# Layer norm in the FFN's PSUM bank, an earlier load of a row's first FFN tile, and transposes three slots behind the scores with ScalarE's copies of them ahead of the exponential

### Which function is being tuned?

```python
x = x + attn(layernorm(x), W_in, b_in, W_out, b_out)      # x: [8, 1024, 256] f32
x = x + ffn(layernorm(x), w_gate, w_up, w_down)

def attn(x, W_in, b_in, W_out, b_out):                   # 16 heads of 64, causal
    proj = x @ W_in.T + b_in                             # q, k, v
    q, k = rope(q, sin, cos), rope(k, sin, cos)
    att = einsum('bhqd,bhkd->bhqk', q, k) / sqrt(64)
    att = softmax(where(tril, att, -inf), axis=-1)
    y = einsum('bhqk,bhkd->bhqd', att, v)                # -> [b, t, 1024]
    return y @ W_out.T + b_out

def fp4_linear(x, w):      # blocks of 16 along the last axis, values of a 4-bit float grid
    return einsum('bsk,nk->bsn', fp4_quant_dequant(x), fp4_quant_dequant(w))

def ffn(x, w_gate, w_up, w_down):                        # 256 -> 704 -> 256
    h = silu(fp4_linear(x, w_gate)) * fp4_linear(x, w_up)
    return fp4_linear(h, w_down)
```

### What does the change do?

- LAG goes from 2 to 3: the transposes of unit u, and ScalarE's copies of them, stand in slot u + 3. On TensorE the transposes come ahead of the product with the values, where they came behind it; on ScalarE the copies come ahead of the exponential and of the FFN's parts, where they came behind both.
- The FFN tile's first transpose moves one slot later (XT_SLOT 3 to 4), and the first gate and up products with it (4 and 6 to 5 and 7); the second half stays at 8 and 10.
- The layer norm of the next row goes through bank 7, the FFN's, in slots 14 to 17, between the FFN's up product and its transposes of h; statistics and normalising move to slots 8 to 12. Bank 6 no longer has it as a user. The first FFN or weight piece that follows in bank 7 waits for it.
- SyncE's order changes: the loads for the layer norm come ahead of the first placing of the rotated queries and keys, both table loads ahead of the second, and the load of the next FFN's first tile ahead of the last placing.

```diff
--- before.py
+++ after.py
@@ -58,7 +58,7 @@
 UNITS = 2 * 4 * 2 * 2
 SLOTS = UNITS + 4
 HEAD = SLOTS + 1 - UNITS
-LAG = 2
+LAG = 3
 NP_BUF = 3
 PV_SLOT, Y_SLOT = 7, 8
 STAT_W = 3 * FF // BLK + 9
@@ -99,7 +99,7 @@
 PT_SLOT = [8, 0, 4, 0]
 
 
-XT_SLOT, GU_SLOT, HT_SLOT, DN_SLOT = 3, (4, 6, 8, 10), (15, 16), 17
+XT_SLOT, GU_SLOT, HT_SLOT, DN_SLOT = 4, (5, 7, 8, 10), (15, 16), 17
 FFN0 = (3, 19)
 FFN0_TAIL = (0, 1, 2, 3)
 TAIL_SLOTS = DN_SLOT + 4
@@ -140,21 +140,20 @@
 
 
 LN_CHUNKS = NT // 2
-LN_STAT, LN_NORM = (7, 9, 13, 15), (8, 10, 14, 16)
-LN_SLOT = (10, 12, 17, 18)
+LN_STAT, LN_NORM = (8, 9, 10, 11), (9, 10, 11, 12)
+LN_SLOT = (14, 15, 16, 17)
 BIAS_SLOT = (10, 12, 14, 16)
 PROJ_SLOT = (25, 29, 33, SLOTS)
 
 
 BANK6 = {}
-for _last in (False, True):
-    _users = [(PV_SLOT + 4 * k, 0, "pv", k) for k in range(NBLOCK)]
-    _users += [(at, 1, "v", k) for k, at in enumerate(V_SLOT)]
-    _users += [(at, 2, "ln", k) for k, at in enumerate(LN_SLOT) if _last]
-    _users += [(at, 3, "proj", k) for k, at in enumerate(PROJ_SLOT)]
-    _users.sort()
-    for _before, _user in zip([(0, 0, None, 0)] + _users, _users):
-        BANK6[(_last, *_user[2:])] = _before[2:]
+_users = [(PV_SLOT + 4 * k, 0, "pv", k) for k in range(NBLOCK)]
+_users += [(at, 1, "v", k) for k, at in enumerate(V_SLOT)]
+_users += [(at, 2, "proj", k) for k, at in enumerate(PROJ_SLOT)]
+_users.sort()
+for _before, _user in zip([(0, 0, None, 0)] + _users, _users):
+    BANK6[_user[2:]] = _before[2:]
+
 
 
 def seq_program(nc, x, win, wout, bqk, bv, bout, wg, wu, wd, cos, sin, ident, maskb, out):
@@ -463,13 +462,11 @@
 
         def bank6_free(eng, s, kind, k):
 
-            before, at = BANK6[(s.last, kind, k)]
+            before, at = BANK6[(kind, k)]
             if before == "pv":
                 eng.wait_ge(y_lo, NBLOCK * s.n + at + 1)
             elif before == "v":
                 eng.wait_ge(v_ok, 4 * s.n + at + 1)
-            elif before == "ln":
-                eng.wait_ge(ln_lo, LN_CHUNKS * (s.b + 1) + at + 1)
             elif before == "proj":
                 eng.wait_ge(proj_add, 4 * (s.n + 1) + at + 1)
             else:
@@ -581,33 +578,26 @@
 
             def one(s, following):
                 if s.last:
-                    sp.wait_ge(rope_mul, 4 * s.qkv(1) + 2)
-                    settle(sp)
-                    for k in range(2):
-                        ln_load((s.b + 1) % B, k)
+                    for half in range(2):
+                        sp.wait_ge(rope_mul, 4 * s.qkv(1) + 2 * half + 2)
+                        settle(sp)
+                        for k in (2 * half, 2 * half + 1):
+                            ln_load((s.b + 1) % B, k)
                 place(s.qkv(1), 1, 0)
-                if s.last:
-                    sp.wait_ge(rope_mul, 4 * s.qkv(1) + 4)
-                    settle(sp)
-                    for k in range(2, LN_CHUNKS):
-                        ln_load((s.b + 1) % B, k)
                 sp.wait_ge(qk_mm, 4 * s.qkv(1) + 4)
                 settle(sp)
                 w_in_load(0, (s.g + 1) % G)
                 if s.last:
-                    sp.wait_ge(ln_tr, LN_CHUNKS * (s.b + 1) + 2)
-                    settle(sp)
-                    table_load(0)
+                    for half in range(2):
+                        sp.wait_ge(ln_tr, LN_CHUNKS * (s.b + 1) + 2 * half + 2)
+                        settle(sp)
+                        table_load(half)
                 place(s.qkv(1), 1, 1)
                 if s.weights:
                     fw_start(2 * s.g + 1)
                 sp.wait_ge(v_mm, 4 * s.n + 4)
                 settle(sp)
                 w_v_load((s.g + 1) % G)
-                if s.last:
-                    sp.wait_ge(ln_tr, LN_CHUNKS * (s.b + 2))
-                    settle(sp)
-                    table_load(1)
                 place(s.qkv(0), 0, 0)
                 sp.wait_ge(qk_mm, 4 * s.qkv(0) + 4)
                 settle(sp)
@@ -618,13 +608,13 @@
                         ffn_load(s.b - 1, 2 * s.g + 2, 0)
                 if s.last:
                     mid_store(s, 0)
+                    sp.wait_ge(mid_out[0], 16 * (s.b + 1))
+                    settle(sp)
+                    ffn_load(s.b, 0, 0)
                 place(s.qkv(0), 0, 1)
                 if s.last:
                     for c in (1, 2):
                         mid_store(s, c)
-                    sp.wait_ge(mid_out[0], 16 * (s.b + 1))
-                    settle(sp)
-                    ffn_load(s.b, 0, 0)
                 if s.ffn:
                     ffn_store(s.b - 1, 2 * s.g + 1, 1, s.nf)
                     if not s.last:
@@ -720,8 +710,14 @@
                 if slot in V_SLOT:
                     v_piece(s, V_SLOT.index(slot))
                 if s.last and slot in LN_SLOT:
-                    bank6_free(pe, s, "ln", LN_SLOT.index(slot))
-                    ln_piece(s.b + 1, LN_SLOT.index(slot), filler)
+                    k = LN_SLOT.index(slot)
+                    if k > 0:
+                        pe.wait_ge(ln_lo, LN_CHUNKS * (s.b + 1) + k)
+                    elif s.ffn:
+                        pe.wait_ge(signals[0].up, 2 * (s.nf + 1))
+                    else:
+                        pe.wait_ge(fw_lo, FW_ROUND[2 * s.g + 1])
+                    ln_piece(s.b + 1, k, ps[:, 7, :])
 
             def proj(s, slot):
                 if slot in PROJ_SLOT:
@@ -843,6 +839,8 @@
                     if r < FW_ROUND[u + 1]:
                         if at == 0:
                             pe.wait_ge(fw_q, u + 1)
+                            if s.last and m == 1:
+                                pe.wait_ge(ln_lo, LN_CHUNKS * (s.b + 2))
                         if r > 0:
                             pe.wait_ge(fw_lo, r)
                         for j in range(4 if at == 0 else 2):
@@ -853,10 +851,12 @@
                 if s.weights:
                     fw(s, slot)
                 if s.ffn:
+                    if s.last and slot == FFN0[0] + HT_SLOT[0]:
+                        pe.wait_ge(ln_lo, LN_CHUNKS * (s.b + 2))
                     for m in range(2):
                         ffn_piece(streams[m], s.nf, slot - FFN0[m])
 
-            steps(pe, (scores, pv, transposes, ffn, fill, proj))
+            steps(pe, (scores, transposes, pv, ffn, fill, proj))
             for j in range(2):
                 for slot in range(-1, TAIL_SLOTS):
                     for k, stream in enumerate(tail):
@@ -899,7 +899,7 @@
                 if slot in V_SLOT:
                     v_part(s, V_SLOT.index(slot))
                 if s.last and slot in LN_SLOT:
-                    ln_part(s.b + 1, LN_SLOT.index(slot), filler)
+                    ln_part(s.b + 1, LN_SLOT.index(slot), ps[:, 7, :])
 
             def exp(s, u):
                 if u >= UNITS:
@@ -1000,7 +1000,7 @@
                     for m in range(2):
                         ffn_piece(streams[m], s.nf, slot - FFN0[m])
 
-            steps(act, (y_part, exp, ffn, pt_copies, fill))
+            steps(act, (y_part, pt_copies, exp, ffn, fill))
             for j in range(2):
                 for slot in range(-1, TAIL_SLOTS):
                     for k, stream in enumerate(tail):
```

### Where does the old version spend its time?

One profiled execution on the slowest core, in us unless ns is written; L12 is line 12 of the kernel. 1 busy time (PEld: TensorE's weight loads), 2 busy tenths in 40 slices (PEclk: granted clock), 3 DMA queues, 4 the chain that ended last, 5 costly groups with the idle time before them and its releaser, 6 DMA issues.

```text
span 3765.6 us, 75847 instructions
## 1 busy us (share of the span) xinstructions
PE 3138.7 (83%) x21873; PEld 2564.2 (68%) x21873; DVE 2501.9 (66%) x5144; ACT 1932.2 (51%) x4757; POOL 1757.2 (47%) x1951
## 2 busy tenths in 40 slices
PE   4888888888888788888888888888788888888865
PEld 3766677766777667776677767777677766777654
DVE  5666666776766666776666766666666675766667
ACT  3555555554555455555455545555455544555431
POOL 4444455444445545445345544445345444445531
PEclk8999999999999999999999999999999999999987
DMA  7333333233333343233333333233333333333320
GB/s 241 94 95 104 106 99 80 79 105 91 88 85 92 84 113 81 78 88 96 91 91 86 86 92 97 77 86 105 87 88 88 84 94 90 84 85 92 86 68 17
DMA packets 226648, 345.69 MB, mean 92 GB/s; under 512 B 56720, under 2 KB 101776, under 8 KB 226320
## 3 DMA queue, kind: packets, MB, share of 16 engines
q1 hardware_dynamic: 226320, 342.07, 33.4%
HBM read 112.21 MB, written 25.17 MB: 36 GB/s over the span
## 4 chain that ended last, share of the span: by engine, by line
PE 51%; DVE 20%; issue 11%; SPq 7%; ACT 6%; DMA 2%; POOL 2%; DVEq 1%; ACTq 0%; POOLq 0%
PE ps L788 12%; PE ps L669 8%; PE ps L671 7%; PE ps L670 7%; PE ps L771 7%; PE ps L755 4%; PE ps L756 4%; DVE nmax L1097 3%; ACT arena L938 3%; DVE rot L1063 2%; SPq L521 2%; SPq L522 2%; SPq L520 2%; DVE h L1026 2%; DVE h L1027 2%
## 5 line engine op out<-in xcount | busy, mean ns | idle before, releaser
L1281 POOL TENSOR_SCALAR arena<-arena,rinv 128x128 f32<-128x128 f32 (+7 forms) x1029 | 806.1, 783 | 1768.2 <-DVE rinv L1105 1767.5
L915 ACT ACTIVATE arena<-ps,nmax 128x128 f32<-128x128 f32 (+7 forms) x1029 | 765.6, 744 | 1268.3 <-DVE nmax L1097 1266.9
L1097 DVE TENSOR_REDUCE nmax<-ps 128x1 f32<-128x128 f32 (+7 forms) x1029 | 767.5, 746 | 545.7 <-PE ps L758 520.3
L771 PE MATMUL ps<-identf,arena 128*128 128x128 f32 x4612 | 731.4, 284 | 310.6 <-POOL arena L1281 158.8
L771 PEld LDWEIGHTS ps<-identf,arena 128*128 128x128 f32 x4612 | 498.1, 142 | 421.1 <-ACT arena L938 202.6
L938 ACT COPY arena<-ps 128x512 f32<-128x512 f32 (+3 forms) x1539 | 692.7, 483 | 107.3 <-PE ps L788 87.6
L788 PE MATMUL ps<-arena,v 128*64 128x256 f32 (+1 forms) x5120 | 562.7, 366 | 42.8 <-DVE xT L1054 31.3
L755 PE MATMUL ps<-kh,qs 128*128 128x384 f32 (+5 forms) x1541 | 563.0, 367 | 30.4 <-DMA kl<-rot 20.7
L756 PE MATMUL ps<-kl,qs 128*128 128x384 f32 (+5 forms) x1541 | 529.7, 345 | 0.0
L788 PEld LDWEIGHTS ps<-arena,v 128*64 128x64 f32 x5120 | 353.8, 138 | 207.5 <-issue 49.2
L1267 POOL TENSOR_TENSOR rot<-rot 128x512 f32<-128x512 f32 x262 | 338.4, 1292 | 51.3 <-DVE rot L1063 51.3
(11 more groups left out here) (222 smaller groups left out, 5943.5 us busy)
## 6 DMA issues: line engine op xcount, KB each, us to landing
qs<-rot SPq DMA_DIRECT2D x1040, 64.0 KB, 2.0
kh<-rot SPq DMA_DIRECT2D x1040, 64.0 KB, 2.0
kl<-rot SPq DMA_DIRECT2D x1040, 64.0 KB, 2.0
w_in<-win_split SPq DMA_DIRECT2D x65, 512.0 KB, 3.7
w_v<-wv_split SPq DMA_DIRECT2D x33, 512.0 KB, 3.3
w_out<-wout_split SPq DMA_DIRECT2D x33, 512.0 KB, 3.9
resid<-in_x SPq DMA_DIRECT2D x9, 1024.0 KB, 6.1
mid<-resid SPq DMA_DIRECT2D x32, 256.0 KB, 2.3
```

The costliest lines, as they stand in the source:

```text
L771: mm = pe.transpose(ps[:, 4 + tg % 2, j * P:(j + 1) * P], prob(u, (j0 + j) * P, P), identf[:, :])
L915: act.activation(prob(u, 0, w).rearrange("p (c k) -> p c k", k=chunk), src, ACT.Exp, bias=nmax[:, u % STATS:u % STATS + 1], scale=1.0, acc ...
L1097: dve.tensor_reduce(nmax[:, u % STATS:u % STATS + 1], ps[:, b0:b0 + w // chunk, 0:chunk], axis=AX.XY, op=ALU.max, negate=True).then_inc(ma ...
L1281: pool.tensor_scalar(pr, pr, rinv[:, u % STATS:u % STATS + 1], 1.0, ALU.mult, ALU.mult).then_inc(prob_ok, 1)
```

### What were the times without the change?

| what | value |
|---|---|
| median of 3 runs | 3769.02 us (3760.46 to 3769.07) |
| the profiled execution | 3767.48 us, span 3765.6 us |
| mean granted TensorE clock | 0.956 |
| TensorE matmuls busy | 3138.7 us, 83% |
| VectorE busy | 2501.9 us, 66% |
| ScalarE busy | 1932.2 us, 51% |
| GpSimd busy | 1757.2 us, 47% |
| chain that ended last | PE 51%, DVE 20%, issue 11%, DMA queue of SyncE 7%, ACT 6% |

### What was predicted before the run?

TensorE was taken to set the time, with about 627 us idle of 3766. Removals of 233, 62 and 20 us sum to 315; with half expected back, net about 160 us, giving 3610 us, range 3525 to 3700.

### Did it help?

The kernel now needs 8.6% less time.

| | before | after |
|---|---|---|
| median | 3768.36 us | 3443.86 us |
| ratio, with its 95% interval | | 0.9144 (0.9122 to 0.9166) |
| span of the profiled execution | 3765.6 us | 3436.0 us |
| TensorE matmuls busy | 3138.7 us (83%) | 3048.5 us (89%) |
| TensorE's remaining time (span less busy) | 626.9 us | 387.5 us |

The account below looks back on a forecast made before the run.

Parts of the forecast that it names:

- What the change can win is TensorE's idle time: Whole kernel: TensorE's matmuls set the time, so the possible gain is its idle time, about 627 us of 3766.
- Three quarters of the 310 us before the transposes go, 233 us: Transposes of the probabilities: one more slot for GpSimd and copies ahead of the exponential remove 233 of 310 us idle.
- Half of the 124 us at the tile's start, 62 us: FFN tile's start, behind VectorE's quantising chain: the later transpose and a row's earlier first tile load remove 62 us.
- 20 us from the layer norm: Row's end: of 31 us before the values' matmuls and 19 us before the layer norm's transposes, 20 us go.
- Half of the sum comes back as new waits: Exponential behind two copies, second gate nearer the first up, VectorE's in-order queue: half of 315 us returns, net about 160.
- The strongest way to the other side: Wide blocks: the longer path to the exponential delays scores 0.6 us in some 500 units; 3790 us or more; slower 0.06.

### Why the prediction had the direction right and the size wrong

**The main cause.** TensorE was the engine that set the time, and it lost it in two places that take turns: before the transposes of the probabilities (310 us idle) and before the first transpose of an FFN tile (124 us). The change opens both. It needs the lag of 3 and the copies ahead of the exponential together for the first, and the tile's transpose one slot later for the second. With all of it those waits are 5 and 59 us and the kernel takes 0.9144 of its time before. With ScalarE's copies put back behind the exponential it takes 1.0084, with the lag put back to 2 (and the product with the values ahead of the transposes, which alone moved nothing measurable at a lag of 3) 1.0072: each undoes the whole gain. With the tile's slots put back it takes 0.9479, 126 us more than the whole change.

**"What the change can win is TensorE's idle time": this is the step that failed.** The sum took the whole gain from idle time and had no term for busy time, which it put at nothing without a reason. The same matmuls were busy 3138.7 us before and 3048.5 us after: 90 of the 330 us that the span lost, and more than half of the 165 us by which the forecast missed. The idle time alone, 239 us less, would have left about 3529 us, inside the stated range.

**"Three quarters of the 310 us before the transposes go, 233 us": the second step, a term too small.** 305 us went, 72 more. The two reasons were right: with the lag of 3 and the copies behind the exponential GpSimd's wait is 1.8 us, so one more slot does remove it (though the rows had waits of up to 4.5 us, longer than the 3.5 us that the prediction counted for a slot), and with the copies ahead and a lag of 2 no wait for ScalarE is left. But either remedy without the other makes the other wait grow. With the copies put back ScalarE's was 252.9 us (151.3 before), and the product with the values waited 186.8 us as well; with the lag put back GpSimd's was 372.9 us (158.8 before). Only together are the transposes free.

**"Half of the 124 us at the tile's start, 62 us": the number came out, partly by luck.** The wait fell by 65 us, but as the difference of two larger effects that the prediction didn't have. With the later slot and the layer norm's changes, and without the attention part, it fell to 22 us. With the attention part TensorE comes to the tile earlier while VectorE's quantising chain has not moved, so without the later slot the wait was 211 us, in 58 places. The later slot therefore saved 152 us of idle time there (211 less 59), while the gate product then waited about 46 us for VectorE's half of the tile.

**"20 us from the layer norm": about right for its own waits, too small for what it is worth.** The waits around it, of the products with the values for VectorE's part of it and of its own transposes, added up to 53 us before (31.3, 18.7 and 2.9). Those around it in its new place (the next projection 15.0, its transposes 7.5, the FFN's transposes behind it 3.2) are 26 us, 27 us less. Beside the attention part it is worth more. From the kernel with only the lag and the two orders changed (0.9691) to the whole change with the tile's slots put back (0.9479), a step of its bank, its slots and the earlier loads alone, the kernel took 80 us less. How these divide wasn't run.

**"Half of the sum comes back as new waits": the amount was right, the share was not.** The prediction took 315 us away and gave 155 of them back, for a net 160 us. The gross removal was 397 us (305, 65 and 27), and 158 us of it came back, in places of the kind it named (66 us of scores waiting for an exponential, some 40 us more before the gate product, the rest in small pieces), for a net idle time 239 us lower. That is 40% of the gross. The half was a guess; the amount fits because a share too large was taken of a sum too small.

**Where the 90 us of busy time lie.** Two things are visible. First, the mean granted clock rose from 0.956 to 0.963, with two levels, half and full. An estimate of what it cost: in windows of 10 us, TensorE's busy time times what the clock lacked to 1 adds up to 98 us before and 69 after, so some 29 us. The steady row bears out that this is the smaller part: its busy time fell by 10 us with a mean clock of 0.98 in both kernels. Secondly, a wait that breaks a run of matmuls makes the run itself longer. In the kernel before, seven transposes in one run, and seven whose weight loads waited for ScalarE after the fourth, 0.23 us, which count as busy in the matmuls' row:

```profile
1503.03 0.93 PE L771 MATMUL ps<-identf,arena 128*128 128x128 f32 x7
```

```profile
1507.42 1.19 PE L771 MATMUL ps<-identf,arena 128*128 128x128 f32 x7
...
1508.06 0.31 PEld L771 LDWEIGHTS ps<-identf,arena 128*128 128x128 f32 x3 [0.23 <-ACT arena L938]
```

TensorE waited before these transposes 382 times in the kernel before and 11 times after, and the transposes' own busy time fell from 731.4 to 687.2 us. Over all its lines TensorE waited 567 times before and 301 times after. The busy time without the clock's share, 3041 and 2980 us by the estimate above, fell by 61 us, or 0.23 us for each wait less, about what the pair above shows. The other six kernels fall into the same two groups: with 225 to 305 waits it is 2970 to 2990 us, with 487 to 555 it is 3025 to 3030. No run changed the number of waits by itself, so this stays an estimate.

**The strongest way to the other side** was that the exponential behind the copies would hold up the scores by 0.6 us in some 500 units. That is 300 us, and it doesn't lead to the 3790 us given with it: 300 us on top of the forecast would be 3910. It held them up 67 times, 66.5 us in all. The copies' own waits rose from 107.3 to 449.7 us, but a copy ahead of the exponential mostly uses time in which ScalarE waited for the maximum anyway: that wait fell from 1266.9 to 676.3 us. The timeline of the kernel after shows it in a wide block, where the exponential follows the copies without a gap:

```profile
1520.14 0.75 ACT L938 COPY arena<-ps 128x512 f32<-128x512 f32 x2
1520.82 1.02 ACT L915 ACTIVATE arena<-ps,nmax 128x896 f32<-128x896 f32 x1
1521.82 0.85 ACT L938 COPY arena<-ps 128x512 f32<-128x512 f32 x2
1522.55 1.03 ACT L915 ACTIVATE arena<-ps,nmax 128x896 f32<-128x896 f32 x1
```

**Why together it is more than the sum.** The attention part alone (the lag and the two orders) took 0.9691 of the time and the rest alone (layer norm, loads and the tile's slots) 0.9708, 116 and 110 us of 3768; the whole change took off 322, 96 more than the two. Alone, each let TensorE arrive earlier at a wait that it had not touched: with the attention part alone the wait at the tile's start rose from 124 to 205 us; with the rest alone the wait before the transposes rose from 310 to 347 us. Much of what was lost that way is clock and not idle time. TensorE's idle time fell by 123 and 97 us alone and by 239 together, not far from the sum, though the kernel before differs by 23 us between the two chips. The clock's share, by the same estimate as above, was 98 us before, 143 with the attention part alone (mean clock 0.937), 83 with the rest alone and 69 with the whole change, where the two steps added up would give 128: 59 of the 96 us.

### What carries over to other kernels?

When the engine that sets the time waits in several places for other engines' chains, sum what each fix removes, and then ask at which of the other waits it would be given back; if the change opens that one too, discount less (here 40% of the idle time removed still came back). In a pipeline laid out in slots, lag, number of buffers and the order of parts inside a slot have to fit together: look for the ring that closes within one slot (here exponential, copy, transpose, exponential), and for the consumer that a longer lag brings too near (here the product with the values, 186.8 us). Give busy time a term of its own in the sum: fewer waits also meant shorter matmul time here, 90 us.

### What did the hardware show that was not expected?

The granted clock made up about half of a wait's price. With the tile's slots put back the span was 124 us longer than with the whole change: 58 us of it were idle time of TensorE and 66 us were longer matmuls, at a mean clock of 0.937 against 0.963. After a wait of 6.8 us before a tile's first transpose a 128x512 product took 0.63 us, where one of the same shape had taken 0.40 us before the wait. The trace's clock has two levels there, full (2.4 GHz) and half (1.2 GHz); a mean of 0.76 or 0.73 in a window is a mixture.

The Trainium skill, in "TensorE: Matmul & The Clock Gate", Part 1, says the same: a gate with these two rates that follows how busy TensorE has been, in which idleness throttles and activity releases. By that rule the trace agrees: the mean clock of the stretch was 1.00 before the wait, 0.76 and 0.73 in the 10 us of the wait and the 10 us behind it, and 1.00 again after these.

The kernel before, with many short waits (382 before the transposes, 0.8 us in the mean, and 58 of 2.1 us at the tile's start), kept a higher mean clock (0.956) than the two kernels whose 58 waits at the tile's start were 3.5 and 3.6 us in the mean (0.937 in both): in these kernels few long waits went with more lost clock than many short ones.
